# Layer normalisations: the inverse root by one seed operation and one quartic, the rows signalled per batch

### What is the reference?

```python
def _layernorm(x, axis=-1, eps=1e-05):
    m = jnp.mean(x, axis=axis, keepdims=True)
    v = jnp.var(x, axis=axis, keepdims=True)
    return (x - m) / jnp.sqrt(v + eps)
...
    x = x + _L0_xattn_ref(_layernorm(x, axis=-1), ctx_1024, ...)   # 16 heads of 64, softmax
    x = x + _L0_attn_ref(_layernorm(x, axis=-1), ...)              # causal, latent, with rope
    x = x + _L0_ffn_ref(_layernorm(x, axis=-1), ...)               # 8 experts, the best one
    x = x + _L1_xattn_ref(_layernorm(x, axis=-1), ctx_1024, mask_BxSxS2_bk0, ...)  # relu squared
    x = x + _L1_attn_ref(_layernorm(x, axis=-1), ...)              # one head
    x = x + _L1_ffn_ref(_layernorm(x, axis=-1), ...)               # 16 experts, the best 8, one shared
```

### What does the change do?

The variance plus epsilon is held in `h` and its bits, read as an integer, give the seed `y` in one operation (times -0.5, plus a constant) in place of shift and subtract. Three Newton rounds are replaced by t = y y h and the product of two quadratics in t with y. The per-batch row operations each raise `xn_ready`, and `turn_xn` waits before each of its two transposes. The `seed` tile goes, and `nwt` has six rows for four.

```diff
--- before.py
+++ after.py
@@ -63,7 +63,10 @@
 TOPK = 8
 ROUTE_SCALE = 2.826
 EPS = 1e-5
-RSQRT_SEED = 0x5F3759DF
+
+RSQRT_SEED = 0x5F1A5680
+RSQRT_U = (-0.6773455209680205, 0.9603146885992204)
+RSQRT_W = (-3.180971844186523, 2.961082869628344)
 
 WARM = 7
 
@@ -128,8 +131,7 @@
         rope = A.take("rope_sb", (P, 2, S))
         stats = A.take("stats", (P, B, 6))
         mv = A.take("mv", (P, B, 2))
-        nwt = A.take("nwt", (P, 4, B))
-        seed = A.take("seed", (P, 2, B), I32)
+        nwt = A.take("nwt", (P, 6, B))
         max2 = A.take("max2", (P, 2 * 2))
         nmax = A.take("nmax", (P, 2))
         rowsum = A.take("rowsum", (P, B * H, 2))
@@ -555,8 +557,8 @@
 
             def turn_xn(layer):
 
-                pe.wait_ge(xn_ready, layer + 1)
                 for b in range(B):
+                    pe.wait_ge(xn_ready, B * layer + b + 1)
                     last = nc.tensor.transpose(ps[:, 5, b * S:(b + 1) * S], xn[:, b, :], ident[:])
                 last.then_inc(xnT_psum, 1)
                 pe.wait_ge(xnT_ready, layer + 1)
@@ -1375,21 +1377,20 @@
                     s = v.bn_aggr(mv[:, b, :], stats[:, b, :])
                 link(s)
 
-                var, y, t, half = (nwt[:, i, :] for i in range(4))
-                v.tensor_scalar(half, mv[:, :, 1], EPS, -0.5, ALU.add, ALU.mult)
-                link(v.tensor_scalar(var, mv[:, :, 1], EPS, None, ALU.add))
-                link(v.tensor_scalar(seed[:, 0, :], var.bitcast(I32), 1, None, ALU.logical_shift_right))
-                link(v.tensor_scalar(y.bitcast(I32), seed[:, 0, :], -1.0, float(RSQRT_SEED), ALU.mult, ALU.add))
-                for _ in range(3):
-                    for b in range(B):
-                        s = v.scalar_tensor_tensor(t[:, b:b + 1], y[:, b:b + 1], half[:, b:b + 1],
-                                                   y[:, b:b + 1], ALU.mult, ALU.mult)
-                    link(s)
-                    link(v.scalar_tensor_tensor(y, t, 1.5, y, ALU.add, ALU.mult))
+                h, y, t, u, w, m = (nwt[:, i, :] for i in range(6))
+                link(v.tensor_scalar(h, mv[:, :, 1], EPS, None, ALU.add))
+                link(v.tensor_scalar(y.bitcast(I32), h.bitcast(I32), -0.5, float(RSQRT_SEED), ALU.mult, ALU.add))
                 for b in range(B):
-                    s = v.tensor_scalar(xn[:, b, :], x[:, b, :], mv[:, b, 0:1], nwt[:, 1, b:b + 1],
-                                        ALU.subtract, ALU.mult)
-                s.then_inc(xn_ready, 1)
+                    s = v.scalar_tensor_tensor(t[:, b:b + 1], y[:, b:b + 1], h[:, b:b + 1],
+                                               y[:, b:b + 1], ALU.mult, ALU.mult)
+                link(s)
+                v.scalar_tensor_tensor(u, t, RSQRT_U[0], t, ALU.add, ALU.mult)
+                link(v.scalar_tensor_tensor(w, t, RSQRT_W[0], t, ALU.add, ALU.mult))
+                link(v.scalar_tensor_tensor(m, u, RSQRT_U[1], y, ALU.add, ALU.mult))
+                link(v.scalar_tensor_tensor(y, w, RSQRT_W[1], m, ALU.add, ALU.mult))
+                for b in range(B):
+                    v.tensor_scalar(xn[:, b, :], x[:, b, :], mv[:, b, 0:1], nwt[:, 1, b:b + 1],
+                                    ALU.subtract, ALU.mult).then_inc(xn_ready, 1)
 
 
             dve.wait_ge(load["x"], 16)
```

### What did one profiled run look like?

The page is one execution under the profiler, slowest core; times in us unless marked ns, Lnnn a source line. Parts: engine busy times, 40 slices in busy tenths (PEclk is TensorE's granted clock), DMA queues, the critical chain, the costliest instruction groups (busy, mean ns, idle before and its releaser), DMA issues.

```text
span 445.9 us, 8251 instructions
## 1 busy us (share of the span) xinstructions
PE 408.6 (92%) x3222; PEld 338.5 (76%) x3222; DVE 333.9 (75%) x518; ACT 272.1 (61%) x398; POOL 223.9 (50%) x134
## 2 busy tenths in 40 slices
PE   8987999999989999998998886999799999975996
PEld 6865999999978999998986355664578888853795
DVE  4799899888878988884735847505889999953764
ACT  4577788777778777776522463210189999943244
POOL 0133799997789888865402482000066646500024
PEclk9999999999999999999999996999989999999899
DMA  6949877879997797877940000999940000010000
GB/s 213 278 124 206 195 179 166 193 178 207 210 210 160 174 204 166 190 168 234 424 167 0 2 0 0 212 204 197 242 202 1 4 3 1 3 32 0 0 2 12
DMA packets 19510, 59.81 MB, mean 134 GB/s; under 512 B 5904, under 2 KB 7696, under 8 KB 18064
## 3 DMA queue, kind: packets, MB, share of 16 engines
q1 hardware_dynamic: 19472, 59.30, 53.9%
HBM read 19.30 MB, written 0.13 MB: 44 GB/s over the span
## 4 chain that ended last, share of the span: by engine, by line
PE 56%; DVE 14%; SPq 8%; issue 7%; DMA 6%; ACT 6%; POOL 1%; POOLq 0%; ACTq 0%; DVEq 0%
SPq L533 6%; PE ps L635 6%; PE ps L637 6%; PE ps L636 6%; PE ps L613 5%; PE ps L614 5%; PE ps L615 5%; DMA kstack<-k_lo 4%; PE ps L993 3%; PE ps L899 3%; PE ps L920 3%; DVE w_ring L1576 3%; DVE max L1422 3%; DVE y_sq L1412 2%; PE ps L568 2%
## 5 line engine op out<-in xcount | busy, mean ns | idle before, releaser
L386 POOL TENSOR_TENSOR dT_lo<-z_sq,dT_hi 128x1024 fp32r<-128x1024 f32 x56 | 133.3, 2402 | 31.1 <-ACT dT_hi L1022 31.0
L1087 ACT ACTIVATE y_sq<-ps,nmax 128x1024 f32<-128x1024 f32 x64 | 70.8, 1112 | 40.7 <-DVE nmax L1451 38.6
L1422 DVE TENSOR_REDUCE max<-ps 128x1 f32<-128x1024 f32 x64 | 77.9, 1218 | 19.7 <-PE ps L615 19.6
L635 PE MATMUL ps<-dT_hi,ctx_hi 128*128 128x256 f32 x256 | 74.3, 290 | 1.9 <-POOL dT_lo L386 1.9
L1412 DVE STREAM_TRANSPOSE y_sq<-y_sq 128x1024 f32<-128x1024 f32 x60 | 74.0, 1234 | 0.0
L637 PE MATMUL ps<-dT_hi,ctx_lo 128*128 128x256 f32 x256 | 72.4, 283 | 0.0
L636 PE MATMUL ps<-dT_lo,ctx_hi 128*128 128x256 f32 x256 | 72.3, 283 | 0.0
L1576 DVE SCALAR_TENSOR_TENSOR w_ring<-ps,neg_nbias,cap 128x1024 f32<-128x1024 f32 x56 | 67.6, 1277 | 3.1 <-PE ps L899 3.1
L1228 ACT ACTIVATE p_ring<-w_ring,nbias_sb 128x1024 f32<-128x1024 f32 x56 | 62.2, 1146 | 1.9 <-DVE w_ring L1576 1.2
L1022 ACT ACTIVATE dT_hi<-z_sq 128x1024 fp32r<-128x1024 f32 x60 | 61.5, 1059 | 2.7 <-PE ps L637 2.5
L613 PE MATMUL ps<-ctxT_hi,qk_hi 128*128 128x512 f32 x128 | 52.5, 410 | 3.7 <-ACT y_sq L1087 3.5
(11 more groups left out here) (210 smaller groups left out, 653.4 us busy)
## 6 DMA issues: line engine op xcount, KB each, us to landing
z_sq<-y_sq SPq DMA_DIRECT2D x240, 128.0 KB, 2.4
w_sb<-in_w SPq DMA_DIRECT2D x2, 2048.0 KB, 15.7
kstack<-k_hi SPq DMA_DIRECT2D x8, 512.0 KB, 10.5
kstack<-k_lo SPq DMA_DIRECT2D x8, 512.0 KB, 12.0
ctx_raw<-in_ctx_nat SPq DMA_DIRECT2D x8, 256.0 KB, 7.9
ctxT_raw<-in_ctx_t SPq DMA_DIRECT2D x1, 2048.0 KB, 8.9
wg_sb<-in_wg SPq DMA_DIRECT2D x1, 1088.0 KB, 13.2
wu_sb<-in_wu SPq DMA_DIRECT2D x1, 1088.0 KB, 16.1
```

Of the source, the lines that this page charges most:

```text
L386: return engine.tensor_tensor(d_ring(dT_lo, m), z_chunk(m), d_ring(dT_hi, m), ALU.subtract)
L635: mm(acc, hi[:, k, :], dT_hi[m % 3][:, cols], start=(k == 0), stop=False)
L1087: nc.scalar.activation(out_t, keys, ACT.Exp, bias=nmax[:, hs % 2:hs % 2 + 1], scale=SCALE0, accum_out=rowsum[:, hs, p:p + 1]).then_inc(exp ...
L1422: return v.tensor_reduce(max2[:, 2 * (hs % 2) + p:2 * (hs % 2) + p + 1], slot(2 * hs + p), AX.XY, ALU.max)
```

### How fast was the old version?

| | before |
|---|---|
| median of 3 runs | 448.25 us (447.93 to 448.42) |
| span of the profiled execution | 445.9 us |
| TensorE matmul busy | 408.6 us (92%) |
| VectorE busy | 333.9 us (75%) |
| ScalarE busy | 272.1 us (61%) |
| GpSimd busy | 223.9 us (50%) |
| chain that ended last | TensorE 56%, VectorE 14%, SyncE's queue 8%, issue 7%, DMA 6%, ScalarE 6% |

### Did it help?

About level: a run takes 0.44% less time than it did.

| | before | after |
|---|---|---|
| median of 19 runs each, side by side | 448.25 us (446.58 to 451.06) | 446.54 us (444.21 to 450.89) |
| ratio after / before | | 0.9956, 95% interval 0.9934 to 0.9977 |
| span of the profiled execution | 445.9 us | 444.8 us |
| mean granted TensorE clock of that execution | 0.984 | 0.981 |
| VectorE busy, instructions | 333.9 us, 518 | 328.8 us, 488 |

The medians lie 1.7 us apart. The ratio, times 448, gives 2.0 us (1.0 to 3.0); it leaves out one of the changed kernel's 19 runs, at 450.89 us, which counted as slow. The two profiled executions differ by only 1.1 us.

A forecast was written before the change was run, and what follows sets the result against it. TensorE was taken to bound most of the kernel, waiting for VectorE at normalisations unless filler covers it. Gains of 1.1 us (fifth) and 0.8 (third) sum to 1.9, taking 448.25 to about 446.4 us, range 445.4 to 447.4.

The forecast's parts named there:

- Price of one normalisation: VectorE's chain at any one normalisation: two Newton rounds and a seed step go, two linked steps come, net 0.96 us saved.
- Signalling per batch: At the transposes after a normalisation: the first transpose runs under the second row operation, about 0.15 us more gained.
- Third normalisation: TensorE idles 3.23 us for xn; new steps still caught behind three GpSimd operations, to about 269.0; gain 0.8 us, passed on.
- Fifth normalisation: TensorE idles 1.79 us for xn there, more than the saving, so about 1.1 us are gained.
- Sixth normalisation: Sixteen filler matmuls run there from 412.49 to 417.35 and the change leaves them; gain 0.
- Fourth normalisation: The scores there wait 1.82 us for kstack, not for the normalisation, so no gain of its own.
- First and second normalisation: VectorE is ahead of TensorE at both, so gain 0.

### Why was the prediction right?

The kernel took 446.54 us where 446.4 was predicted, in a range of 445.4 to 447.4: a gain of 1.7 us by the medians, 2.0 (1.0 to 3.0) by the ratio, and 1.9 predicted. The main cause is that VectorE's chain of tiny operations is 0.97 us shorter per normalisation (1.46 us instead of 2.43) and that this chain was the last thing TensorE waited for at two of six places, the third and the fifth. The mechanism was right. That the total came out within 0.2 us is partly luck, because three terms were off by 0.4 to 1.1 us and cancel.

Price of one normalisation, predicted 0.96 us from counting the rounds that go and the steps that come: measured 0.97. Counting linked steps at 0.20 us and the pair at 0.38 was exact.

Signalling per batch, predicted 0.15 us at each exposed place: with one wait for both rows the stretch of the third normalisation, up to the router's matmuls, grew by 0.11 us, and the whole kernel was no slower (446.75 us). Right in kind, and too small to see in the time.

Third normalisation, predicted 0.8 us, since three of GpSimd's subtractions would catch the new steps too, to about 269.0. The row operations began at 269.36 us in an execution that stood 0.33 us later, so at 269.03. That gave 1.0 us up to the router's matmuls, the overlap included. Up to the next cross-attention's scores the gain was larger: 58.14 us from the output projection ahead of it instead of 59.89, and over all profiles with the copies and loads as they were 58.1 on average (six) against 60.0 (four), 1.9 us. The prediction passed only its 0.8 on. What it lacked is the clock behind the shorter wait: from the router's matmuls to the last key and value projection the kernel before took 6.26 us and the changed one 5.00 (granted clock 0.68 and 0.84 from 272 to 282 us), and so the copies into kstack started 2.3 us sooner. This came in five of seven profiles with the new root and GpSimd's work as it was, with a start 13.7 to 13.8 us behind the output projection. In the other two it was 15.0, and with the old root 15.5 to 16.1. With the change at this place alone the time was 448.02 beside 448.56 us, not resolved.

Fifth normalisation, predicted 1.1 us: measured 1.08 (4.93 us instead of 6.01, from the fourth sublayer's output projection to the fifth's projections) where the twelve filler matmuls ran at the full clock and took 2.76 us. In six other profiles with the new root there and twelve fillers, they took 3.85 to 4.44 us and held TensorE. The stretch then took 5.55 to 5.69 us, where the old root with such fillers took 6.00 to 6.51. On average the new root had 5.5 us (eight profiles) and the old one 6.2 (five), a gain of 0.7. So this term was too large: that a fixed filler costs up to 1.7 us more at the lower clock, and so hides the saving, was left out.

Sixth normalisation, predicted 0 since sixteen fillers ended with xn: they did cover it, and the saving was there and hidden. With ten fillers instead of sixteen the changed kernel went to 444.91 us, the kernel before stayed at 448.28. But the stretch did not stay as it was. From the fifth sublayer's projections to the last gate's matmuls it took 12.43 us before and 13.50 after, as the fillers ran slowly (5.85 us for sixteen, before 4.86). With sixteen fillers, the seven profiles with the new root at the sixth have 12.1 to 13.9 us, 13.2 on average, and the three with the old root 11.9 to 12.5, 12.3 on average. So the 0 was nearer to a loss of 0.9 us. Why the clock was lower there more often is open, and three profiles are few. One of those three had its fillers at the full clock, and TensorE waited 1.18 us for xn; in such an execution the new root would have gained.

Fourth normalisation, predicted 0 because the scores wait for kstack: right. TensorE's wait of 0.60 us for xn there went, and the wait for kstack grew from 1.82 to 3.55 us. It took up the fourth's saving and part of what the third gave.

First and second normalisation, predicted 0 because VectorE is ahead of TensorE: not so at the first, where TensorE waited 0.40 us for xn in the kernel before and its projections began 0.51 us sooner in the changed one (7.30 instead of 7.81 us). That gained nothing, since the chain that ended last went there through the load of the context and VectorE's work on it.

In sum the distances give 1.9 + 0.7 - 0.9 = 1.7 us where 0.8 + 1.1 + 0 was predicted. In the two profiled executions the third gave 1.75 us, the fifth 1.08, the sixth took 1.07, 0.33 were lost ahead of the third and 0.36 between the fourth's scores and its output projection, so that the span was only 1.1 us shorter. This division rests on the profiles. In time the change at the third, the fifth and the other four alone gave 0.9, 0.6 and 0.2 us of means, none clear of its uncertainty.

### What carries over to other kernels?

A filler of a fixed number of matmuls is cut to the length of the wait it covers. When the wait is made shorter, recount it, or the filler keeps the gain (2 us here). Count its length at the lower clock too. A chain of tiny operations on VectorE is priced by linked steps, 0.20 us each here, and by what GpSimd does at that moment: with three GpSimd subtractions moved out of its way the chain at the third normalisation took 1.45 us instead of 4.52. The kernel then took 443.26 us, 3.8 less than the changed kernel (ratios 0.9879 and 0.9964), twice the gain of the shorter arithmetic, though the stretch up to the next scores shows only 1.2 to 1.4 us of it and the mean granted clock was higher as well (0.989 instead of 0.981).

### What did the runs show of the hardware?

Over 55 runs of the kernel before, the mean granted clock of a run ranged from 0.977 to 0.990, and the time fell by 3.5 us for each 0.01 of it (correlation -0.87; over all 89 runs beside the experiments 3.3 us and -0.84). Runs at 0.985 and above took 447.2 us on average, runs at 0.978 and below 450.9. The changed kernel, 19 runs, had 445.1 and 448.1. At a like clock the change is worth 2.1 to 2.8 us. It did not keep all of that: its mean granted clock was 0.980 (31 runs), that of the kernel before 0.982 (89 runs). Why is open.

Stretches at the lower clock stood behind waits of TensorE, but not behind each. In a profile of the changed kernel with ten instead of sixteen fillers before the sixth normalisation, the router's four matmuls behind the wait for xn took 1.02 us, and in the profile of the changed kernel 0.61, after waits of 2.06 and 2.05 us. From TensorE's timeline, with ten fillers and then as it was:

```profile
270.50 1.02 PE L843 MATMUL ps<-wr_sb,xnT 128*128 128x8 f32 x4 [0.47 <-ACT xnT L1024]
```

```profile
270.83 0.61 PE L843 MATMUL ps<-wr_sb,xnT 128*128 128x8 f32 x4 [0.47 <-ACT xnT L1024]
```

The work ahead was the same in both, so whether the clock is low there differs from execution to execution. The Trainium skill, page "TensorE: Matmul & The Clock Gate", section "What's actually happening", says that the gate passes all or half of the pulses and that warm-up varies from run to run. The rows fit both.

A VectorE operation on two numbers per partition, 0.16 us alone, took 1.12 to 1.25 us beside a 1.24 us GpSimd subtraction, and each subtraction held up one such operation. The last of a row of slow copies landed 15.7 to 16.3 us after its issue in nine profiles with DMA loads issued 5 us behind it, 14.80 in a tenth, and 14.6 to 15.2 in four with the loads further behind.
